# A Perceiver layer in fp32: the Wo product in three passes of high and low parts, and a reordered loop, last section and feed-forward

## The diff under test

The attended values of each pair go to a small buffer `oTf`; ScalarE rounds them into `oT`, and GpSimd (VectorE for the last pair) writes the rest to `oT_lo`. Wo is loaded to `wo_s` and split into two parts, and its product is an `mm3`. To make room, the residual `xres` is loaded after the last scores, into the place of `kT`. In the loop the scores rotate through three PSUM banks, and the transposes of the probabilities come two at a time. Around the last pair, `scan` comes earlier and a GpSimd memset waits for `ptdiag_made`. In the feed-forward, the transposes of the second half's tokens are spread over four slices, slices run on across the two halves, the last two down products follow each other, the branch's two sides change places, and ScalarE's queue stores the first half.

```diff
-        oT = R.put("oT", [P, G, T, NB])
+        oT = R.put("oT", [P, G, T, NB], F32R)
+        oTf = R.put("oTf", [P, G, T, 2])
+        oT_lo = Region(x_at).put("oT_lo", [P, G, T, NB], F32R)
-        woT = R.put("woT", [P, DC, D])
-        w2 = R.put("w2", [P, G, D])
+        woT = R.put("woT", [P, 2, DC, D], F32R)
+        w2 = Region(w_at).put("w2", [P, G, D])
+        wo_s = Region(R.at).put("wo_s", [P, DC, D])
+        xres = Region(kt_at, p_at - kt_at).put("xres", [P, NT, D])
-        T_BANK = (5, 6, 5, 6)
+        S_BANK = (4, 5, 6, 4, 5, 6, 4, 5)
+        T_BANK = (5, 6, 7, 6)
-        X3_BANK = ((5, 6, 7, 0), (4, 5, 6, 7))
+        X3_BANK = ((5, 6, 7, 0), (2, 0, 2, 0))
...
 # DMA queue
-            wait_alone(sp, k_filled, 4 * NPAIR)
-            sp.dma_start(woT[:], wo).then_inc(wo_in, 16)
+            wait_alone(sp, v_filled, 4 * NPAIR)
+            sp.dma_start(wo_s[:], wo).then_inc(wo_in, 16)
+            wait_alone(sp, s_filled, 8 * NPAIR)
+            sp.dma_start(xres[:], x_tb).then_inc(xr_in, 16)
...
 # GpSimd
+            def o_low(p):
+                if isinstance(p, int) and p == 1:
+                    pool.wait_ge(xt_filled, 8)
+                wait_alone(pool, o_hi, p)
+                cols = bass.ds(2 * p - 2, 2)
+                pool.tensor_tensor(oT_lo[:, :, :, cols], oTf[:], oT[:, :, :, cols].bitcast(F32), ALU.subtract
+                                   ).then_inc(o_lo, 1)
+                wait_alone(pool, o_lo, p)
...
                 mask_made(p + 1, False)
+                if not (isinstance(p, int) and p < 1):
+                    o_low(p)
                 block_queries(p + 1, False)
...
+            o_low(NPAIR - 1)
+            pool.wait_ge(ptdiag_made, NPAIR)
+            for k in range(DC):
+                pool.wait_ge(wo_hi, k + 1)
+                pool.tensor_tensor(woT[:, LO, k, :], wo_s[:, k, :], woT[:, HI, k, :].bitcast(F32), ALU.subtract
+                                   ).then_inc(wo_lo, 1)
...
             pool.wait_ge(s_biased, 8 * NPAIR)
+            pool.wait_ge(ptdiag_made, NPAIR)
             for u in range(2):
                 ins = pool.memset(q2bd[:, u], 0.0)
...
 # TensorE, scores
-                if n == 1 and not first:
-                    pe.wait_ge(pt_made, 4 * p - 1)
-                if not (first and n < 2):
-                    pe.wait_ge(s_biased, 8 * p + n - 1)
-                ins = mm3(bank[4 + n % 2][:, 0:SP_], lambda a: qbd[:, a, b, g, :],
+                if n == 2 and not first:
+                    pe.wait_ge(pt_made, 4 * p)
+                if n >= 3:
+                    pe.wait_ge(s_biased, 8 * p + n - 2)
+                ins = mm3(bank[S_BANK[n]][:, 0:SP_], lambda a: qbd[:, a, b, g, :],
...
 # TensorE, end of a step
-                for i in range(4):
-                    values(q, i, 1 - par)
-                    probs_turn(p, i)
+                for b in range(2):
+                    values(q, 2 * b, 1 - par)
+                    values(q, 2 * b + 1, 1 - par)
+                    probs_turn(p, 2 * b, first)
+                    probs_turn(p, 2 * b + 1, first)
...
 # TensorE, Wo
                 for k in range(DC):
-                    ins = pe.matmul(bank[2 + i % 2][:], oT2[:, k, i * P:(i + 1) * P], woT[:, k, :],
-                                    start=k == 0, stop=k == DC - 1)
+                    if i == 0:
+                        pe.wait_ge(wo_lo, k + 1)
+                        pe.wait_ge(o_lo, NPAIR + k)
+                    ins = mm3(bank[2 + i % 2][:], lambda a: oT2[a][:, k, i * P:(i + 1) * P],
+                              lambda b: woT[:, b, k, :], k == 0, k == DC - 1)
                 ins.then_inc(r1_filled, 1)
...
 # TensorE, feed-forward (feed_forward's order of work)
+                rows_in(0, 0, 0)
+                rows_in(1, 1, 0)
+                pe.wait_ge(x2_made, NT)
+                for k in range(DC):
+                    if k == 0:
+                        down(0, 0, first=True)
+                        pe.wait_ge(xh_made, 3 * NT)
+                    pe.wait_ge(h_made, k + 1)
+                    turn_x3(1, k)
+                    if k:
+                        down(k, k % 2)
+                    rows_in(2 + k, k % 2, 0, turn=k)
+                down(DC, DC % 2)
+                rows_in(6, 0, 0)
+                down(5, 1)
...
+                rows_in(NJ, 0, 1)
+                down(NJ - 1, 1, last=True)
+                rows_in(NJ + 1, 1, 1)
+                pe.wait_ge(x3_made, 4)
+                down(NJ, 0, first=True)
...
+                rows_in(2 * NJ - 2, 0, 1)
+                rows_in(2 * NJ - 1, 1, 1)
+                down(2 * NJ - 3, 1)
+                down(2 * NJ - 2, 0)
+                down(2 * NJ - 1, 1, last=True)
...
-            with pe.If(some_wide > 0):
-                feed_forward(PASSES, PASSES)
-            with pe.Else():
-                feed_forward(((HI, HI), (HI, LO)), ((HI, HI), (LO, HI)))
+            with pe.If(some_wide < 1):
+                feed_forward(((HI, HI), (HI, LO)), ((HI, HI), (LO, HI)))
+            with pe.Else():
+                feed_forward(PASSES, PASSES)
...
 # ScalarE
+            def o_high(p):
+                act.wait_ge(o_moved, p)
+                act.copy(oT[:, :, :, bass.ds(2 * p - 2, 2)], oTf[:]).then_inc(o_hi, 1)
...
                 keys_hi(p + 1, 0, bank[0])
+                if not (isinstance(p, int) and p < 1):
+                    o_high(p)
                 keys_hi(p + 1, 1, bank[1])
...
+            act.wait_ge(wo_in, 16)
+            for k in range(DC):
+                act.copy(woT[:, HI, k, :], wo_s[:, k, :]).then_inc(wo_hi, 1)
...
+            for g in range(G):
+                act.wait_ge(*((o_part, g + 1) if g < G - 1 else (o_moved, NPAIR)))
+                act.copy(oT[:, g, :, 2 * last:2 * last + 2], oTf[:, g]).then_inc(o_last, 1)
...
 # VectorE, the last pair
             for n in range(2, 6):
                 bias_in_(last, n)
+            scan(last)
             maxes(last, 0)
...
             tail_diag(last)
-            scan(last)
...
-            out_move(last, NPAIR)
+            out_move(last, NPAIR, at_end=True)
+            for g in range(G):
+                dve.wait_ge(o_last, g + 1)
+                cols = slice(2 * last, 2 * last + 2)
+                dve.tensor_tensor(oT_lo[:, g, :, cols], oTf[:, g], oT[:, g, :, cols].bitcast(F32), ALU.subtract
+                                  ).then_inc(o_lo, 1)
```

More of the change, by code:

```diff
@@ L81, in perceiver_kernel @@
         halfneg = R.put("halfneg", [P, P])
-        xres = R.put("xres", [P, NT, D])
+        x_at = R.at
+        x1 = R.put("x1", [P, NT, D])
         stats = R.put("stats", [P, NT, 6])
@@ L169, in perceiver_kernel @@
         m2, s2, rs2 = (R.put(n, [P, H]) for n in ("m2", "s2", "rs2"))
-        oT2 = oT[:].rearrange("p g t b -> p g (t b)")
+        oT2 = [t[:].rearrange("p g t b -> p g (t b)") for t in (oT, oT_lo)]
         xh = (xh_first, xh_second)
@@ L277, in _ @@
             for half in range(2):
-                sp.dma_start(xres[:, 4 * half:4 * half + 4, :], x_bt[:, 4 * half:4 * half + 4, :]
+                sp.dma_start(x1[:, 4 * half:4 * half + 4, :], x_bt[:, 4 * half:4 * half + 4, :]
                              ).then_inc(x_in[half], 16)
@@ L342, in _ @@
                         load_d(2 * it + (first + u), u)
-            for i in range(0, NT, 2):
+            for i in range(NT // 2, NT, 2):
                 sp.wait_ge(x3_made, i + 2)
                 sp.dma_start(out[:, i:i + 2, :], xres[:, i:i + 2, :]).then_inc(out_stored, 16)
-            sp.wait_ge(out_stored, 16 * NT // 2)
+            sp.wait_ge(out_stored, 16 * 3)
         @block.gpsimd
@@ L452, in _ @@
             pool.wait_ge(q_made, 2 * G)
-            with pool.Fori(0, (NPAIR - 2) // 2) as it:
+            step(0, 0)
+            step(1, 1)
+            with pool.Fori(1, (NPAIR - 2) // 2) as it:
                 for u in range(2):
@@ L520, in scores, with probs_turn @@
                     pe.wait_ge(qbd_made, p + 1)
[L521 to L525 removed]
+                if n == 2 and not first:
[3 more added lines that the diff above has]
+                ins = mm3(bank[S_BANK[n]][:, 0:SP_], lambda a: qbd[:, a, b, g, :],
                           lambda c: kT[:, c, g, b, :], True, True)
                 ins.then_inc(s_filled, 1)
[L529 removed]
+            def probs_turn(p, n, first=False):
                 b, c = divmod(n, 2)
@@ L532, in probs_turn @@
                     pe.wait_ge(norm_done, 2 * p + b + 1)
-                if n >= 2:
-                    pe.wait_ge(pt_made, 4 * p + n - 1)
+                if n == 2 and not first:
+                    pe.wait_ge(o_moved, p)
+                if n == 3:
+                    pe.wait_ge(pt_made, 4 * p + 2)
                 for g in range(G):
@@ L565, in step @@
                     attend(p - 1, 1 - par, second)
+                if first:
+                    pe.wait_ge(q_made, 2 * G)
                 scores(p, 2, first)
@@ L586, in turn_x @@
```

(179 more changed lines are left out.)

22 lines of the change are left out of this document (9 added, 13 removed).

## The program it belongs to

```python
# x: 32 x 32 x 512, ctx: 32 x 257 x 512, 16 heads of 32
x = x + cross_attention(layernorm(x), ctx, ctx, mask) # q, k, v by Wq, Wk, Wv; relative bias, mask, softmax
...                                                   # cross_attention ends with: return out @ Wo.T + bo
x = x + l2_attention(layernorm(x))                    # shared q_weight, then v_weight, out_w, out_b
gate, up = n @ wg.T, n @ wu.T                         # n = layernorm(x), int32 weights times 1/127, 1536 hidden
x = x + (silu(gate) * up) @ wd.T
```

## The kernel as it stood

| | before |
|---|---|
| time, median of 3 runs | 779.74 us (779.44 to 781.99) |
| the profiled execution: time / span | 779.52 / 777.8 us |
| TensorE busy | 752.6 us (97%) |
| VectorE / ScalarE / GpSimd busy | 473.6 / 329.5 / 342.5 us (61 / 42 / 44%) |
| chain that ended last: TensorE / VectorE / ScalarE / DMA | 90 / 5 / 2 / 1% |
| chain, by line: `mm3` (L497) / Wo (L709) | 70 / 4% |
| granted TensorE clock, mean | 0.998 |

### Its profile

One profiled execution on the slowest core, in us unless ns is written; L12 is line 12 of the kernel. 1 busy time (PEld: TensorE's weight loads), 2 busy tenths in 40 slices (PEclk: granted clock), 3 DMA queues, 4 the chain that ended last, 5 costly groups with the idle time before them and its releaser, 6 DMA issues.

```text
span 777.8 us, 15936 instructions
## 1 busy us (share of the span) xinstructions
PE 752.6 (97%) x5897; PEld 594.8 (76%) x5897; DVE 473.6 (61%) x897; ACT 329.5 (42%) x642; POOL 342.5 (44%) x455
## 2 busy tenths in 40 slices
PE   8999999999999999999999999789999979999997
PEld 7788888888888888888888888644765447887885
DVE  5835466466466466466466457747457786666654
ACT  5436235245244244244244333221366655554542
POOL 3655656656656556557557564800296200000000
PEclk9999999999999999999999999999999999999999
DMA  8342111211211211201201122200010023444442
GB/s 322 138 144 78 46 73 59 59 60 57 70 48 57 81 37 57 87 31 57 88 30 57 34 72 122 100 2 0 1 63 21 1 71 121 135 148 136 148 136 107
DMA packets 18099, 61.40 MB, mean 79 GB/s; under 512 B 2192, under 2 KB 4880, under 8 KB 15120
## 3 DMA queue, kind: packets, MB, share of 16 engines
q1 hardware_dynamic: 17488, 59.85, 22.5%
q10 hardware_dynamic: 576, 1.05, 0.4%
HBM read 58.80 MB, written 2.10 MB: 78 GB/s over the span
## 4 chain that ended last, share of the span: by engine, by line
PE 90%; DVE 5%; ACT 2%; DMA 1%; issue 1%; SPq 1%; DVEq 0%; ACTq 0%
PE bank L497 70%; PE bank L709 4%; PE bank L536 4%; PE bank L769 3%; PE bank L553 3%; DMA xres<-in_x_bt 1%; PE bank L757 1%; PE bank L745 1%; DVE Pn L1176 1%; PE bank L741 1%; PE bank L544 1%; PE bank L681 1%; ACT pbd L1000 1%; PE bank L641 0%; PE bank L586 0%
## 5 line engine op out<-in xcount | busy, mean ns | idle before, releaser
L497 PE MATMUL bank<-wvT,ctxT 128*128 128x512 f32 x768 | 189.5, 396 | 0.0
L497 PE MATMUL bank<-ctxT,wkT 128*128 128x512 f32 x768 | 186.1, 392 | 0.3 <-DVE ctxT L1130 0.3
L497 PEld LDWEIGHTS bank<-wvT,ctxT 128*128 128x128 f32 x768 | 140.8, 188 | 27.6
L497 PEld LDWEIGHTS bank<-ctxT,wkT 128*128 128x128 f32 x768 | 140.0, 188 | 27.7 <-issue 0.5
L392 POOL TENSOR_TENSOR ctxT<-ctxs,ctxT 128x2048 fp32r<-128x2048 f32 x15 | 69.1, 4608 | 94.8 <-ACT ctxT L871 94.5
L497 PE MATMUL bank<-xn3T,wT 128*128 128x512 f32 x384 | 92.4, 392 | 4.2 <-issue 4.2
L867 ACT COPY V<-bank 128x512 f32<-128x512 f32 x64 | 37.6, 587 | 138.8 <-PE bank L497 138.5
L1193 DVE COPY PT<-bank 128x512 f32<-128x512 f32 x64 | 43.8, 687 | 78.8 <-PE bank L536 78.8
L497 PEld LDWEIGHTS bank<-xn3T,wT 128*128 128x128 f32 x384 | 72.0, 188 | 21.1 <-issue 5.2
L932 ACT ACTIVATE Pn<-Pn,nmax 128x257 f32<-128x257 f32 x128 | 63.6, 500 | 51.2 <-DVE nmax L1181 51.2
L1176 DVE TENSOR_TENSOR Pn<-bank,biasmask 128x257 f32<-128x257 f32 x128 | 49.8, 420 | 50.6 <-PE bank L497 50.6
(11 more groups left out here) (153 smaller groups left out, 984.9 us busy)
## 6 DMA issues: line engine op xcount, KB each, us to landing
ctxs<-in_ctx SPq DMA_DIRECT2D x15, 1024.0 KB, 4.8
w_int<-in_ffn_w SPq DMA_DIRECT2D x24, 512.0 KB, 3.6
w_scan<-in_ffn_w SPq DMA_DIRECT2D x16, 576.0 KB, 3.7
w_int<-in_ffn_w SPq DMA_DIRECT2D x24, 256.0 KB, 2.6
xres<-in_x_bt SPq DMA_DIRECT2D x2, 1024.0 KB, 12.4
xres<-in_x_tb SPq DMA_DIRECT2D x1, 2048.0 KB, 7.8
out<-xres SPq DMA_DIRECT2D x4, 512.0 KB, 3.0
masku<-in_mask SPq DMA_DIRECT2D x16, 64.2 KB, 4.4
```

The source lines that it names most:

```text
L497: ins = pe.matmul(dst, lhs(a), rhs(b), start=first and n == 0, stop=last and n == len(passes) - 1)
```

## Forecast, written ahead of the run

TensorE was taken to bound the kernel wherever the change acts, busy 97% of the span. Wo 4.2, loop 2.3, feed-forward waits 1.8 and branch 1.4 sum to 9.7 us: 779.7 to 770.0 us, range 766.0 to 773.5.

## Timing with the edit

The kernel now needs 1.3% less time.

The changed kernel takes 770.15 us in the median of four runs (767.45, 768.12, 772.19 and 772.41) against 779.59 us before: a ratio of 0.9872, with a 95% interval of 0.9826 to 0.9919. The profiled execution is the 772.41 us one, with a span of 770.7 us against 777.8.

A forecast was written before the change was run, and what follows sets the result against it.

The forecast's parts named there:

- The loop: Attention loop: a third score bank removes TensorE's waits for scores inside the loop, about 2.3 us; grouping transposes changes no work.
- Wo: Wo product: three passes replace fp32, 5.6 us less for eight tiles, reduced by new waits to a net 4.2 us.
- cheaper matmuls: Wo product: twelve matmuls take 2.77 us against 3.47 us a tile, 0.70 us a tile, 5.6 us for eight.
- a wait at the seventh tile: Wo's seventh tile: TensorE needs the bank near 534.9 us, VectorE's tile 4 add ends near 536.0, a 1.1 us wait.
- splitting the last pair's values: Before Wo's first matmul: splitting the last pair's values costs some 0.3 us.
- The feed-forward: Feed-forward: spread transposes and slices across halves remove 1.8 us of waits; exchanged branch sides return about 1.4 us.
- waits for `xn3T` and `hT`: Feed-forward: spread transposes and slices running across the halves remove waits of 1.1 us for xn3T and 0.7 for hT.
- issue at the branch: Around the feed-forward branch: about 1.4 of 4.2 us of issue comes back from exchanged sides; the least certain term.
- The strongest way to a slower kernel: Loop: added ScalarE rounding or later transposes make TensorE wait 0.9 us in each of 14 steps; 12.6 us, giving 782.6.

## Afterwards

### Why the time fell as forecast, and which steps behind it failed

The forecast was 770.0 us with a range of 766.0 to 773.5, and 770.15 us was measured. The direction was right, but the closeness of the sum is luck, twice over. Its errors cancelled: the loop gave nearly three times its term, Wo about a quarter of its term, and two losses weren't in it. And 770.15 us is the middle of two pairs of runs, near 767.8 and 772.3; with six later runs of the same kernel the median of all ten is 772.07 us, still inside the range.

The main cause is the third PSUM bank for the scores in the loop. Put alone into the kernel before, it took the time from 779.66 to 774.16 us, 5.5 of the 9.4 us by which the whole change was measured. In the loop of the changed kernel the chain of waits stays on TensorE without a break, so each step's gain reaches the end.

- **The loop, forecast at 2.3 us.** The mechanism was right and the size was off: the term was taken from the idle time in the list of waits (3.5 us over the whole span, 0.17 us a step). The loop gave 6.4 us in the traces, 0.50 us in each of thirteen steps (28.91 to 28.41) and nothing in the last. Of a step's gain 0.42 us is the third bank: three batches of scores took 1.50 us before and 1.08 us with it. The idle column counts only from the modelled end of the last matmul, which covers most of a short stall; the distance from start to start shows it whole. Perfetto Trace Analysis, a page of the Trainium skill, says in its section on the Tensor Engine Instruction that the end of a matmul is an estimate; the trace agrees, with 0.17 us against 0.42. The rest, 0.09 us a step, lies in the stretch of the value products and the transposes, 12.66 us before and 12.57 after, where the transposes now come two at a time; the forecast had that at nothing.
- **Wo, forecast at 4.2 us: 5.6 for cheaper matmuls, less 1.1 for a wait at the seventh tile and 0.3 for splitting the last pair's values.** Three passes are cheaper, and by the forecast amount: a tile of twelve matmuls takes 2.78 us (518.24 to 521.02) where four fp32 products took 3.47, 5.6 us for eight tiles. The seventh tile waited 1.0 us for VectorE, as forecast. The step that failed is the 0.3 us for the splits, an estimate without a row behind it, made as if nothing ran beside them. GpSimd's residual adds, moved into this place by the change, did run beside them: three of the four splits took 1.3 us and one 0.8, instead of 0.22. TensorE waited 2.24 us, where it had waited 1.42 for the attended values before the change; its granted clock fell to 0.50 (the 1.2 GHz level) behind the wait, and the first tile took 4.88 us (513.36 to 518.24) instead of 2.78. The stage gave 1.1 us. With GpSimd's adds held back, each split took 0.22 us, the wait was 1.64 us, only 0.2 more than before the change, the first tile ran at full clock, and the stage was another 2.1 us shorter; no gain stands out in that kernel's time, 770.36 us. With Wo alone in plain fp32 the stage was only 1.2 us longer than in the changed kernel, and the time, 771.97 us, lies within the changed kernel's scatter.
- **The feed-forward, forecast at 1.8 us of waits and 1.4 us of issue at the branch (time in which the profile shows nothing that TensorE waited for).** On TensorE it gave 4.2 us: all 4.2 us of issue went (3.2 us in a second profile with the old branch), but of the 1.8 us of waits for `xn3T` and `hT`, the transposed tokens and the hidden values, new ones took nearly the whole place (0.9 us for the weights' low parts, 0.4 for xn3T, 0.3 for hT). From the last matmul to the end it took 2.0 us more. Alone on the kernel before, the new feed-forward brought 2.4 us, 779.66 to 777.24. The size, 3.2 us, was near, but again by errors that cancel: the waits gave 0.1 us and not 1.8, the issue 4.2 and not 1.4, and the tail, 2.0 us, was left out.
- **The last pair, not in the sum.** It took 2.9 us more in the profiled execution: TensorE stood 3.23 us within the attention behind the loop for issue, and then ran at half clock for 6 us (granted clock 0.50 from 491 to 497 us). With the load of Wo moved behind the last scores the stall was 1.54 us in the one profile there is, against 2.9 to 3.2 us in four profiles with the load ahead of it, so the load seems to be part of the cause. The scatter of the changed kernel, 767.4 to 773.6 us over ten runs, is larger than this loss. The runs under 768.2 us have a mean granted clock of 0.995 to 0.997 and those from 771.94 us on 0.991, so the slower ones spent more time at the lower clock; no profile of a fast one was caught, and so a link between the stall and the scatter isn't shown.
- **The strongest way to a slower kernel**, new waits in each loop step by the added rounding or the later transposes, did not come: the loop's chain has no wait in it, and ScalarE and GpSimd write the parts of the attended values beside TensorE.

The bank and the feed-forward, each measured alone, make 5.5 + 2.4 = 7.9 us. Of the 9.4 us of the first four runs that leaves 1.5 us for Wo, the transposes and the last pair together; the six later runs, 772.54 us beside 779.89 for the kernel before, gave 7.35 us and leave nothing. So the rest of the change brought little, and how much is within the scatter.

The long tail has a likely source that wasn't tested by itself. GB/s on the DMA queues in forty slices from 764 us to the end, in the changed kernel,

```profile
GB/s 0 0 0 0 0 0 0 196 391 440 391 416 416 391 391 392 416 391 416 367 391 367 391 123 0 0 0 0 0 24 0 0 24 24 0 0 0 0 0 0
```

and from 773 us in the kernel before:

```profile
GB/s 0 0 0 0 0 0 0 0 0 0 0 239 341 478 444 410 444 341 478 444 444 307 478 410 444 341 478 444 410 444 341 478 103 0 0 0 0 0 0 0
```

After the store the changed kernel's queues still move something, and the span goes on for some 2.7 us (16 of 40 slices of 0.17 us) where before it went on for 0.8 (7 slices of 0.12). In this window the changed kernel shows one packet on a queue of the kind "instruction" and the kernel before shows none. The two sides of the branch changed places: the side that runs now comes first in the program and must jump over the other to reach the end, where before it had to jump over the other to begin. The section Instruction fetch mechanics of Runtime: NRT & Kernel Launch, a page of the Trainium skill, says that a taken branch to code outside the current window forces a DMA fetch before execution goes on. The traces agree with that, 3.06 us of issue ahead of the feed-forward before, none after, and 2.0 us more at the end; an exchange of the sides alone was not run, and the store on ScalarE's queue came with the same part of the change, so the source of the tail stays open.

### What to carry to other kernels

Where an engine is busy without a break, measure a short stall by the distance from start to start of its instructions, not by the idle column, and multiply it by the loop count: 0.17 us of idle time was 0.42 us of stall, and a third buffer was worth 5.5 us. When work is moved to make room, look at what will now run beside the few short instructions on the chain: 10 us of GpSimd's adds, off the chain by their own count, cost 2 us by stretching four splits. It is worth setting the measured gain beside the forecast term by term even if the sum comes out, because a right sum can hide a term at three times and another at a quarter of its size.

### What the runs showed of the hardware that was not expected

- VectorE's subtraction of 128 x 64 elements, both inputs in SBUF, took 0.22 us alone and 1.31 us while GpSimd's additions of some 1.23 us each ran, about as long as one of these. The section SBUF: two separate sides of the page SBUF — State Buffer of the Trainium skill says that the pair of ports which the two engines share is locked for a whole instruction, also by a VectorE operation with two SBUF inputs against a GpSimd operation that reads SBUF; the trace agrees. A second place shows a like slowdown with another pair of operations: four normalisations of the last pair took 2.84 us before, while GpSimd's two memsets of 3.55 us together ran, and 1.14 us after, with the memsets later.
- A wait of 2.24 us of TensorE was followed by about 3.5 us at half the clock. Wo's first tile took 4.88 us against 2.78; 1.6 us of that is the clock, since its last nine matmuls took 3.64 us (514.60 to 518.24) where nine at full clock take 2.08. With a wait of 1.64 us, ahead of the same matmuls, the clock stayed full.
- TensorE stood 2.9 to 3.2 us for issue within the straight-line attention behind the loop in the changed kernel and two variants of it, four profiles in all, and 1.5 us in the one where no 1 MB load ran ahead of it; the kernel before, with the same attention there, has no such stall in its profile. What else lengthens it stays open.
